# Chunk order of the wide product in the full slots: one chunk ahead of the next stage's tokens, and three instead of two ahead of W2 where no front tile runs

## What was changed

In a full slot one chunk of the second half (chunk 4) is issued between the middle transposes and the transposes of the next stage's tokens, and three instead of four follow at the end of the slot. In full slots without a front tile (24 to 32), three chunks instead of two stand ahead of the W2 product, and one instead of two between its pieces 1 and 2. The matmuls are the same ones, and accumulate in the same order.

```diff
                 if win_of(n) is not None:
                     win(win_of(n))
+                early = KH if not split else KH // 2 if fr else KH // 2 + 1
                 if bk is not None:
-                    big(bk, 1, 0, KH // 2 if split else KH)
+                    big(bk, 1, 0, early)
...
                         if split:
                             if j == 2:
                                 if bk is not None:
-                                    big(bk, 1, KH // 2, KH)
+                                    big(bk, 1, early, KH)
                                 if mlp_of(n + 1) is not None:
                                     mlp_tokens(mlp_of(n + 1))
...
                 if mid is not None and n != MID:
                     middle(mid)
+                late = KH + 1 if split else KH
+                if bk is not None:
+                    big(bk, 1, KH, late)
                 next_m = mixer_of(n + 1)
                 if next_m is not None:
                     if layer(next_m) == 0:
                         tokens_of_input(next_m)
                     else:
                         drained_of("W2", next_m - BATCH)
                         to_tokens(("mixer tokens", next_m), h[:, stream(next_m), :])
...
                 if bk is not None:
-                    big(bk, 1, KH, K)
+                    big(bk, 1, late, K)
```

## What the kernel has to compute

```python
# _L0_attn_ref: h = x @ Win + bin (1024 -> 128), then four layers:
y = silu(layernorm(h, l1w, l1b))
y = sconv(y, pr + 1j * pi, lr + 1j * li)        # complex decay along the sequence
h = h + y * scl
y = layernorm(h, l2w, l2b)
y = silu(einsum('bld,fd->blf', y, w1) + b1_)    # 128 -> 512
h = h + einsum('blf,df->bld', y, w2) + b2_      # 512 -> 128
# then layernorm(h) @ Wout + bout (128 -> 1024)

# _L0_ffn_ref, the wide product: 1024 x 1024
w = _dequant(base_packed, scales) + ALPHA * w_ortho
return einsum('bsi,oi->bso', x, w)

# reference
x = x + _L0_attn_ref(_layernorm(x), ...)
x = x + _L0_ffn_ref(_layernorm(x), base_packed, scales, w_ortho)
```

## Baseline

| | |
|---|---|
| time, median of 3 runs | 872.13 us (871.22 to 873.16) |
| profiled execution, its time | 872.25 us |
| its span | 870.4 us |
| TensorE matmul (PE) busy | 823.4 us, 95% |
| VectorE (DVE) busy | 671.7 us, 77% |
| ScalarE (ACT) busy | 486.8 us, 56% |
| GpSimd (POOL) busy | 371.4 us, 43% |
| granted TensorE clock | 0.99 |
| chain that ended last | PE 66%, DVE 15%, issue 7%, ACT 6%, POOL 6% |

### Profiler output for the unedited kernel

How to read it: one execution, slowest core, us unless ns; L and a number is a source line. 1 busy time by engine, 2 the same in 40 slices (tenths; PEclk the granted TensorE clock), 3 DMA queues, 4 the chain that set the end, 5 groups by cost and what they waited for, 6 DMA issues and landing times.

```text
span 870.4 us, 12517 instructions
## 1 busy us (share of the span) xinstructions
PE 823.4 (95%) x4042; PEld 643.6 (74%) x4042; DVE 671.7 (77%) x1357; ACT 486.8 (56%) x866; POOL 371.4 (43%) x534
## 2 busy tenths in 40 slices
PE   5779798998999999999999999999999999999998
PEld 5746555666778787887878788877777777888886
DVE  6888799999688988888787878788888885543441
ACT  6566576786566666676566655565555555311211
POOL 5885897665444434444444444222222223121210
PEclk9998899999999999999999999999999999999999
DMA  9311122311221112221221201111111111122111
GB/s 328 134 49 61 61 98 85 109 50 49 73 73 55 63 52 74 73 74 49 73 73 72 74 2 48 50 49 48 49 49 49 49 49 49 49 97 85 61 73 48
DMA packets 18709, 61.12 MB, mean 70 GB/s; under 512 B 1939, under 2 KB 3030, under 8 KB 18646
## 3 DMA queue, kind: packets, MB, share of 16 engines
q1 hardware_dynamic: 18596, 60.32, 19.8%
q10 hardware_dynamic: 50, 0.01, 0.0%
HBM read 43.55 MB, written 16.78 MB: 69 GB/s over the span
## 4 chain that ended last, share of the span: by engine, by line
PE 66%; DVE 15%; issue 7%; ACT 6%; POOL 6%; DMA 0%; DVEq 0%; ACTq 0%; POOLq 0%
PE bank L1307 13%; PE bank L1309 13%; PE bank L1308 13%; PE bank L1301 4%; PE bank L1374 4%; PE bank L1283 3%; DVE ff_rest L1033 2%; PE bank L1486 2%; PE bank L1294 2%; DVE bn_w L969 2%; ACT normed L644 2%; PE bank L1480 2%; PE bank L1481 2%; PE bank L1523 2%; DVE xr L999 2%
## 5 line engine op out<-in xcount | busy, mean ns | idle before, releaser
L1307 PE MATMUL bank<-w_hi,x_hi 128*128 128x512 f32 x508 | 209.0, 411 | 0.0
L1309 PE MATMUL bank<-w_hi,x_lo 128*128 128x512 f32 x508 | 201.2, 396 | 0.0
L1308 PE MATMUL bank<-w_lo,x_hi 128*128 128x512 f32 x508 | 200.6, 395 | 0.0
L999 DVE TENSOR_TENSOR xr<-bank,xr 128x512 f32<-128x512 f32 x128 | 86.5, 690 | 83.4 <-PE bank L1309 83.4
L486 POOL TENSOR_TENSOR rstd<-var,minus_half 128x4 f32<-128x4 f32 x72 | 77.5, 1076 | 163.6 <-DVE var L991 158.9
L469 POOL TENSOR_TENSOR rstd_w<-var_w,minus_half 128x1 f32<-128x1 f32 x64 | 50.0, 782 | 218.7 <-DVE var_w L976 218.0
L644 ACT ACTIVATE normed<-bank,shift,rstd 128x128 f32<-128x128 f32 x288 | 107.4, 466 | 18.2 <-POOL shift L489 18.0
L1309 PEld LDWEIGHTS bank<-w_hi,x_lo 128*128 128x128 f32 x508 | 95.7, 188 | 23.2
L635 ACT ACTIVATE xhat<-xr,shift_w,rstd_w 128x1024 f32<-128x1024 f32 x32 | 39.9, 1246 | 127.6 <-POOL shift_w L473 127.6
L1308 PEld LDWEIGHTS bank<-w_lo,x_hi 128*128 128x128 f32 x508 | 96.0, 189 | 19.6
L1307 PEld LDWEIGHTS bank<-w_hi,x_hi 128*128 128x128 f32 x508 | 95.7, 188 | 19.2
(11 more groups left out here) (153 smaller groups left out, 1613.3 us busy)
## 6 DMA issues: line engine op xcount, KB each, us to landing
xr<-in_L_attn_x_dram SPq DMA_DIRECT2D x32, 512.0 KB, 4.1
out_dram<-xr SPq DMA_DIRECT2D x32, 512.0 KB, 2.9
xin<-in_L_attn_x_dram SPq DMA_DIRECT2D x24, 512.0 KB, 3.2
x_first<-in_L_attn_x_dram SPq DMA_DIRECT2D x8, 512.0 KB, 6.3
xr<-in_L_ffn_w_ortho_dram SPq DMA_DIRECT2D x8, 512.0 KB, 3.4
xr<-n_L_ffn_base_packed_dram SPq DMA_DIRECT2D x8, 256.0 KB, 3.7
W_nat<-in_L_attn_W_dram SPq DMA_DIRECT2D x1, 1024.0 KB, 9.3
z<-in_L_attn_Win_dram SPq DMA_DIRECT2D x1, 512.0 KB, 7.9
```

Of the source, the lines that this page charges most:

```text
L999: vv.tensor_tensor(at, bank[b][:, :], at, ALU.add).then_inc(drained[b], 1)
L1307: mm(ps, hi, w_h, start=first, stop=False)
L1308: mm(ps, hi, w_l, start=False, stop=False)
L1309: return mm(ps, lo, w_h, start=False, stop=last)
```

## Expected

TensorE, busy 95% of the span and issuing in order, was taken as the bound, so only its waits could be won: 872.1 - 4.0 - 0.5 + 0.3 - 0.5, about 867.4 us. Predicted 867.5 us, range 865.0 to 870.3.

## On the chip

Change in run time: -0.37%.

The changed kernel takes 868.82 us (median of 5 runs, 868.19 to 869.93) against 872.13 us before: a ratio of 0.9963, 95% interval 0.9948 to 0.9977, so 3.3 us or 0.37% less. Its profiled execution has a span of 866.4 us against 870.4, at a granted clock of 0.988 against 0.990; 0.8 us of these 4.0 lie ahead of slot 11 (it begins at 238.33 instead of 239.11 us), where nothing was changed.

What follows compares the result with a forecast made beforehand.

Steps and rivals of the forecast that it cites:

- 10 slots at 0.40 us: Gap ahead of the next stage's tokens: a chunk fills it, about 0.40 us a slot, 10 times, 4.0 us.
- the ones with a shorter gap: A few other slots whose gap ahead of the next stage's tokens is shorter: perhaps 0.5 us gained together.
- the four slots before a layer-0 stage: Slots before a layer-0 stage: no gap for the chunk, 0.08 us paid in each, some 0.3 us in all.
- one more change from transposes to matmuls: On TensorE, at the chunk moved ahead of the next stage's tokens: one extra switch costs about 0.08 us.
- The third chunk ahead of W2: Covers the 0.5 us wait for the activations' low part, 8 times, 4.1 us; counted almost nothing, TensorE waiting at MLP's tokens instead.
- slot 32: The slot without the MLP's tokens: only there may the third chunk ahead of W2 keep 0.5 us.
- The step that missed: Moved chunk's effect by slot: gain wherever a gap stands, 0.08 us cost before a layer-0 stage; final features not mentioned.
- The strongest way to slower: Later tokens push statistics, GpSimd's root and normalised tiles past the mixer's feature transposes: some 0.1 us per full slot, about 874 us.

## Review

### Why the prediction was right in direction and range, and which step missed

The prediction had 867.5 us in a range of 865.0 to 870.3, and gave 0.83 to a gain above 0.2%. Measured were 868.82 us against 872.13.

A few words for what follows. A slot is one step of the software pipeline, and what it gains is read from the distance between its first W1 matmul and that of the next slot (W1 and W2 are the two products of the MLP). Full slots are 11 to 32. A chunk is three matmuls of the wide product, 0.70 us. Tokens and features are groups of four transposes on TensorE: the tokens of the next stage come behind the middle transposes, the MLP's tokens stand between the pieces of the W2 product, and the final features come behind the next stage's tokens in slots 16, 17, 24, 25 and 32.

**The main cause.** TensorE takes its matmuls in program order, and in eleven of the full slots it lost 0.48 us between the transposes of the middle tile and those of the next stage's tokens, until VectorE had added the MLP output: the middle transposes started at 442.60 us and take 0.79 us up to what follows, and the tokens started at 443.87. The moved chunk (0.70 us of matmuls that had to be done anyway) fills that gap, and such a slot is 0.46 us shorter. With this chunk alone moved, and two chunks ahead of W2 as before, the kernel took 869.9 us, and its slots were 3.16 us shorter in all, against 3.06 us with the whole change; with only the third chunk ahead of W2 it took 871.87 us, no difference from before. The forecast that nearly all of the gain lies here was right.

**The gap was worth more than forecast.** The prediction counted 10 slots at 0.40 us, 0.5 us for the ones with a shorter gap, and 0.3 us of cost in the four slots before a layer-0 stage. Nine slots with the full gap gave 4.07 us, 0.45 each, and the other two (17 and 25) gave 0.93 us once the final features were out of the way. These are eleven slots, since the wait of slot 11, at 250.54 us, lies ahead of the window from 280 to 740 us in which the waits were counted. Five slots with the short gap gave 0.98 us. The slots before a layer-0 stage cost nothing (0.00 us in 15 and 23).

The price of one more change from transposes to matmuls, 0.08 us, is largely paid back. In a slot with a gap four transposes behind a wait take 0.41 us from start to start (443.87 to 444.28 before), and 0.35 behind matmuls (442.89 to 443.24 after). Where there is no gap, eight transposes took 0.88 us up to the next group of transposes (371.09 to 371.97 before), and 0.79 us up to a chunk (371.47 to 372.26, with the chunk moved in the slots with final features alone).

**The third chunk ahead of W2 gives nothing, as forecast.** Where no front tile runs, three chunks instead of two stand ahead of the W2 product. The prediction said that VectorE's residual for the MLP's tokens comes just in time before the change and does not depend on these chunks, so that the wait of 0.5 us for the low part of the activations only moves to the tokens. Before, eight such waits took 4.1 us between 280 and 740 us; with the third chunk alone seven waits of 0.5 us stand at the MLP's tokens instead, and one of 0.2 us in slot 32. The reason is in ScalarE's and VectorE's timelines of the changed kernel: four activations run one behind another from the second layernorm's xhat on, and VectorE's two subtractions follow them, each having waited for ScalarE, before it can rotate the scan's result back (L1107) and finish the residual (L1115, L1118):

```profile
643.46 0.67 ACT L833 ACTIVATE ff_hi<-bank,par 128x512 fp32r<-128x512 f32 x1
...
645.16 0.70 ACT L835 ACTIVATE ff<-bank,par 128x512 f32<-128x512 f32 x1
...
644.74 0.69 DVE L1033 TENSOR_TENSOR ff_rest<-ff,ff_hi 128x512 fp32r<-128x512 f32 x1 [0.23 <-ACT ff L835]
645.89 0.69 DVE L1033 TENSOR_TENSOR ff_rest<-ff,ff_hi 128x512 fp32r<-128x512 f32 x1 [0.47 <-ACT ff L835]
646.50 1.29 DVE L1107 TENSOR_TENSOR z<-z,turn 128x512 f32<-128x512 f32 x2
647.71 0.75 DVE L1115 SCALAR_TENSOR_TENSOR h<-z,par,h 128x512 f32<-128x512 f32 x1
```

The Trainium skill, "PSUM — Partial Sum Buffer", section "Engine vs sequencer instructions", says that ScalarE's, VectorE's and GpSimdE's queues are strict FIFO; by that rule VectorE can't finish the residual ahead of a subtraction that stands before it and waits, and the trace agrees: the residual's last step starts at 648.49, behind both, and VectorE has no idle time from 645.89 up to it.

In slot 32, which has no such tokens, 0.5 us was forecast to stay won; from its start to the end of the span the changed kernel is 0.2 us shorter, and a later wait for the low part (0.2 us) has appeared there.

**The step that missed.** The prediction took the slots before a layer-0 stage as places where the chunk finds no gap and costs 0.08 us, and a slot with a gap as a gain wherever it stands. It put at nothing what else lies behind the chunk in slots 16, 17, 24 and 25: the transposes of the final features. Moving the chunk ahead of them makes ScalarE start the final features 0.70 us later (0.93 us of waiting instead of 0.23), and ScalarE's next work is the normalised tiles that TensorE wants for the MLP's transposes of the next slot. That chain had no slack: 0.63 us before for a group that takes 0.60 unhindered, 1.29 us after. Slots 16 and 24 became 1.43 us longer together where 0.2 us had been allowed, and 17 and 25 became 0.56 us longer where their two gaps should have given 0.8. With the chunk moved in the slots with final features alone the kernel was slower than before, 874.1 us; with the final features put ahead of the chunk it took 866.74 us, and the four slots were 0.92 us shorter. The loss is therefore that of the order of these two pieces: 2.91 us by the slots' lengths, 2.1 us by the medians.

**Why the number still came near.** The measured terms are 4.07 + 0.98 - 1.43 - 0.56 us, and 0.2 us from slot 32: 3.3 us. The forecast's sum was a gain of 4.7 us, so errors stood against each other: the gaps were put at 4.2 us net (4.0 + 0.5 - 0.3) where the kernel with the final features first shows 5.97 us (1.8 too small), slot 32 at 0.5 instead of 0.2 us, and the loss of 2.91 us was not seen. That the forecast lies only 1.3 us from the measured time is in part luck.

**The strongest way to slower did not come.** The prediction feared that the later tokens of the next stage would push the statistics past the mixer's feature transposes. In slots 26 to 30 the tokens are later and the slots gain their full 0.45 us. Measured from the slot's first W1 matmul, the statistics of slot 27 start at 12.43 us before and at 12.45 us after: they did not move, as the prediction said. In slot 28 of the changed kernel VectorE was busy with the low part of the middle tile until 653.99, and takes the tokens' statistics at 653.90, right behind; the tokens' transposes ended at 653.61:

```profile
652.70 1.29 DVE L1192 TENSOR_TENSOR x_lo<-bank,x_hi 128x512 fp32r<-128x512 f32 x2
653.90 0.75 DVE L987 BATCH_NORM_STATS2 bn<-bank 128x6 f32<-128x256 f32 x2
...
653.01 0.60 PE L1283 MATMUL bank<-ident,h 128*128 128x128 f32 x4
```

### What to carry to other kernels

When filler work on an in-order engine is moved ahead of a wait, look at every instruction that it now stands in front of, not only at the one that waited, and find who needs each of them next: here one small group of transposes in four of the twenty-two full slots took back half of a gain of 6 us. TensorE's list of waits may miss it or show it too small; comparing the length of one group over the slots (1.29 us against 0.60) does. A wait is won only if the chain that releases the next one becomes free earlier too; a chunk that covers a wait in the middle of a chain run by other engines moves the wait to the end of that chain. And measure slot by slot, since the groups of slots gained and lost at once and the total alone hid both.

### What was unexpected of the hardware

Four transposes cost TensorE 0.41 us from start to start when it had stood idle ahead of them (443.87 to 444.28 before the change), and 0.35 us right behind matmuls (442.89 to 443.24 after it), so a filled gap pays back most of what the extra change between groups costs. The wait that the profile lists is no measure of the gap: it lists 0.23 us where 0.48 us were lost and 0.46 us gained. And six profiled executions whose instructions are the same up to slot 11 began that slot at times from 238.33 to 240.16 us, a spread of 1.8 us, more than half of the whole effect. In the earliest of them TensorE's first matmul started at 6.77 us, in the latest at 7.36 us, each behind a DMA; that is 0.6 us of the spread, and the cause of the rest is not shown.
